# A transformer layer on one core: x loaded by pairs of blocks, first products by arrival, and experts chosen by a mask spread over the ranks

## The chip, the cores and the metric

One core of a Trainium2 chip runs the whole kernel. The metric is the device time of one execution in microseconds (us), the median of several runs. The engines are TensorE (PE), VectorE (DVE), ScalarE (ACT), GpSimd (POOL) and SyncE (SP), which issues the transfers. Each engine works through a list of jobs in order and waits on semaphores.

## What is computed

The input is x, 1024 rows of 256. With xn the layer norm of x, the result is x + attention(xn) + experts(xn).

```
Q, K = (xn @ Wq.T + bq, xn @ Wk.T + bk) * 16 ** -0.25      # 16 heads of 16
scores = Q K^T per head, causal; attn = softmax(scores); out = (attn V) @ Wo.T + bo
probs = softmax(xn @ Wr.T + br)                            # 8 experts
e, weight = argmax(probs), max(probs)
h = einsum("nd,erd->ner", xn, A)                           # rank 64
y = einsum("ner,eor->neo", h, B) / 64
result = x + out + y[n, e] * weight
```

All eight experts' h are computed for all rows; those of the experts not chosen are set to zero before the product with B.

## The kernel before

The 1024 rows are eight blocks of 128 (T), in two halves of four (HB). A single list, PLAN, gives PE's order of work, written out by a planner; the job lists of DVE, ACT, POOL and SP are derived from it. A word with a number in front repeats. `wN` are N products that only keep PE warm; `wk`, `wq`, `wv`, `wo`, `at`, `bt`, `wr` turn weights; `x0` to `x3` turn the normalised x (column block i % 2 of half i // 2); `kq0` to `kq7` are the products for keys and queries; `lt`, `lg`, `router`, `choice` belong to the router; `v0` to `v3` are the values; `h`, `ht`, `y` the experts. `mx` is one product whose maxima DVE takes, `m` turns a unit's maxima, `st` two heads' scores, `pv` the weighing with the values, `turn`, `hT`, `out` the way out. A unit is a group of four heads for one half of the rows; there are eight, with 192 mx, 96 st and 48 pv. A dot number (h0.0, h0.1) is a part of a fill, so that other work can stand between the parts.

**Precision.** Weights and xn are split into a rounded high half (ACT, `high_half`) and a low half (DVE, `low_half`), and a product has three terms for each of two column blocks: six matmuls (`product`). Keys and queries are split into three bf16 parts (`high_part`, `rest_of`, `middle_part`, `low_part`; items from 4 on by ACT and POOL in `late_parts` and `cut`), and SP copies the parts into k_stack and q_stack, six transfers of 128 KB for an item (`to_stack`). A unit's mx wait for the stacks that they read. Its first st waits for the row of maxima, which SP copies into q_stack (`maximum_rows`, `m_there`). SP also copies a row of ones into k_stack.

**The experts.** `h_part` makes h for one block of 128 rows, all 512 ranks of all experts: xnT is stationary and a_T moves. DVE multiplies by `onehot` into hm (`chosen_rows`). The fill `ht` turns hm, four transposes, ACT copies them to hmT, and y takes hmT as stationary and b_T as moving operand, four matmuls of 256 columns. h, ht and y go through the one bank misc, which m, turn, hT and out use too (`free_misc`).

**The opening.** SP loads x in two transfers of 512 KB, then Wk, Wq, four transfers of biases, Wr, br, Wv, A, bv, bo, B, the ones and Wo. DVE makes the statistics of the first half, ACT the root, DVE the scale and all four normalised blocks; POOL normalises the second half. kq0 waits for both halves of both column blocks of x. POOL adds bo to x when the plan says `bo`. Two banks hold mx products, so PE is at most two ahead of DVE (`mx_taken`).

## Time and profile before

| | |
|---|---|
| time, median of 3 runs | 207.79 us (207.54 to 207.97) |
| the profiled execution | 207.54 us, its span 205.8 us |
| granted clock of TensorE | 1.00 |
| PE, DVE, ACT, POOL busy | 93%, 70%, 52%, 23% of the span |
| moved by DMA | 11.13 MB |

The span is what the profiler saw, from the first instruction to the last; 1.74 us lie around it. A busy time counts an instruction from start to end, PE's ends are modelled. PE's busy time includes the warming products, which compute nothing.

### The profile page before, as it was taken

The numbers are of one execution on the slowest core, as the hardware profiler recorded it, in microseconds if no ns is written. First come the engines' busy times: TensorE is split into PE (matmuls) and PEld (weight loads), VectorE is DVE, ScalarE is ACT, GpSimd is POOL, SyncE is SP. The second block draws the span as 40 slices with busy tenths as digits, with TensorE's granted clock in tenths as the row PEclk, the third lists the DMA queues.
The fourth block names the chain that finished last, engine by engine and source line by source line (L and its number), as shares of the span: only waits on it lengthen the run. The fifth ranks groups of instructions, "written<-read, shape, count | busy, mean of one in ns | idle before, by whom it ended". The sixth has DMA issues, their size and how long they took to land.

```text
span 205.8 us, 3597 instructions
## 1 busy us (share of the span) xinstructions
PE 190.5 (93%) x1222; PEld 96.0 (47%) x1222; DVE 143.9 (70%) x439; ACT 106.9 (52%) x162; POOL 47.3 (23%) x80
## 2 busy tenths in 40 slices
PE   4896996989999999999999999999999999999982
PEld 1554765544454455543444334453454543354551
DVE  1788279999778977899777886686885954603232
ACT  2346343226433624457625784265564767686830
POOL 8113189241211183100121002200012100233220
PEclk9999999999999999999999999999999999999999
DMA  5897675350000074000000000000000000000112
GB/s 198 237 229 178 169 186 150 100 157 0 2 0 3 3 187 121 5 0 0 0 2 3 2 3 0 2 0 3 0 0 3 0 5 2 0 5 0 53 54 102
DMA packets 14132, 11.13 MB, mean 54 GB/s; under 512 B 4058, under 2 KB 14114, under 8 KB 14114
## 3 DMA queue, kind: packets, MB, share of 16 engines
q1 hardware_dynamic: 14114, 10.90, 19.3%
q8 instruction: 10, 0.16, 0.3%
q14 instruction: 8, 0.07, 0.1%
HBM read 3.42 MB, written 1.05 MB: 22 GB/s over the span
## 4 chain that ended last, share of the span: by engine, by line
PE 74%; DVE 16%; issue 3%; DMA 2%; ACT 2%; POOL 2%; POOLq 0%; DVEq 0%; ACTq 0%
PE bank L1091 18%; PE bank L979 15%; PE st L1070 15%; PE bank L962 7%; PE bank L848 6%; DVE masked L775 5%; PE st L848 4%; DVE pm L773 3%; PE bank L1055 3%; DMA x_sb<-in_L_attn_X 2%; PE bank L854 2%; PE bank L1017 2%; POOL xn_sb L479 1%; PE st L907 1%; PE st L854 1%
## 5 line engine op out<-in xcount | busy, mean ns | idle before, releaser
L631 ACT ACTIVATE prob<-st 128x1024 f32<-128x1024 f32 (+3 forms) x96 | 74.6, 810 | 46.9 <-PE st L1070 46.3
L775 DVE CUSTOM_DVE_ANT_0 masked<-bank,causal 128x128 bf16<-128x128 f32 (+3 forms) x128 | 59.8, 486 | 15.2 <-PE bank L979 14.3
L979 PE MATMUL bank<-k_stack,q_stack 96*128 96x512 bf16 (+3 forms) x192 | 56.2, 331 | 4.9 <-DVE pm L775 3.1
L773 DVE TENSOR_REDUCE pm<-bank 128x1 f32<-128x512 f32 x64 | 44.1, 689 | 9.5 <-PE bank L979 9.2
L487 POOL TENSOR_SCALAR_AFFINE_SELECT prob<-prob 128x512 f32<-128x512 f32 x32 | 20.3, 634 | 122.5 <-ACT prob L631 122.5
L1070 PE MATMUL st<-q_stack,k_stack 98*128 98x512 bf16 (+3 forms) x192 | 44.1, 327 | 0.0
L1091 PE MATMUL bank<-prob,v_aug 128*32 128x512 f32 (+3 forms) x400 | 40.9, 484 | 0.4 <-POOL prob L487 0.4
L979 PEld LDWEIGHTS bank<-k_stack,q_stack 96*128 96x128 bf16 x192 | 17.2, 96 | 47.0 <-DVE pm L775 22.4
L1070 PEld LDWEIGHTS st<-q_stack,k_stack 98*128 98x128 bf16 x192 | 16.4, 98 | 16.7 <-ACT prob L631 5.3
L962 PE MATMUL bank<-b_T,hmT 128*128 128x256 f32 x64 | 17.4, 386 | 0.0
L848 PE MATMUL bank<-a_T,xnT 128*128 128x512 f32 x48 | 16.6, 450 | 0.1
L1091 PEld LDWEIGHTS bank<-prob,v_aug 128*32 128x32 f32 x400 | 8.1, 108 | 13.7 <-issue 9.7
L962 PEld LDWEIGHTS bank<-b_T,hmT 128*128 128x128 f32 x64 | 11.3, 190 | 2.7 <-issue 0.8
L761 DVE SCALAR_TENSOR_TENSOR x_sb<-bank,wgt,x_sb 128x256 f32<-128x256 f32 x8 | 3.9, 484 | 9.8 <-PE bank L962 9.8
L775 DVE DVE_READ_ACCUMULATOR2_ANT pm<- 128x1 f32 x128 | 10.7, 83 | 0.0
L986 PE MATMUL bank<-ident_bf 128*128 128x512 bf16 x26 | 7.6, 440 | 2.8 <-POOL ident_bf L463 2.8
L848 PEld LDWEIGHTS bank<-a_T,xnT 128*128 128x128 f32 x48 | 8.4, 191 | 1.8 <-DVE x_sb L761 0.4
L501 POOL TENSOR_TENSOR parts<-rest,parts 128x512 bf16<-128x512 f32 x6 | 6.9, 1157 | 8.6 <-ACT parts L551 8.2
L825 DVE TENSOR_TENSOR x_sb<-bank,x_sb 128x512 f32<-128x512 f32 x7 | 4.8, 690 | 5.3 <-PE bank L1055 5.3
L529 ACT COPY hmT<-bank 128x512 f32<-128x512 f32 x8 | 4.7, 585 | 6.5 <-PE bank L854 6.4
L1055 PE MATMUL bank<-wo_T,headsT 128*128 128x256 f32 x28 | 7.4, 386 | 0.0
L604 ACT COPY early<-bank 128x512 f32<-128x512 f32 x7 | 4.1, 586 | 5.6 <-PE bank L1091 5.6
(124 smaller groups left out, 174.4 us busy)
## 6 DMA issues: line engine op xcount, KB each, us to landing
k_stack<-parts SPq DMA_DIRECT2D x24, 128.0 KB, 2.5
q_stack<-parts SPq DMA_DIRECT2D x24, 128.0 KB, 2.5
x_sb<-in_L_attn_X SPq DMA_DIRECT2D x2, 512.0 KB, 4.1
out_dram<-x_sb SPq DMA_DIRECT2D x4, 256.0 KB, 2.1
prob<-in_L_ffn_A SPq DMA_DIRECT2D x1, 512.0 KB, 4.4
prob<-in_L_ffn_B SPq DMA_DIRECT2D x2, 256.0 KB, 5.6
prob<-in_L_attn_Wk SPq DMA_DIRECT2D x1, 256.0 KB, 4.9
prob<-in_L_attn_Wq SPq DMA_DIRECT2D x1, 256.0 KB, 5.1
```

The costliest lines, as they stand in the source:

```text
L487: nc.gpsimd.affine_select(out=seen, in_=seen, compare_op=ALU.is_ge, fill=0.0, base=0, pattern=[[0, G], [1, P]], channel_multiplier=-1)\
L501: nc.gpsimd.tensor_tensor(parts[:, i % NPT, 2, :], rest[:, i % 2, :], parts[:, i % NPT, 1, :], ALU.subtract).then_inc(s_cut[i], 1)
L631: nc.scalar.activation(prob[:, s % NP, 2 * hp:2 * hp + 2, 0:w], st[hp][:, :, 0:w], ACT.Exp)\
L773: nc.vector.reduce_max(pm[:, u % 2, 0, h, b:b + 1], src[:, 0:w], AX.X).then_inc(mx_taken, 1)
L775: nc.vector.tensor_tensor_reduce(out=masked[:, i % 2, 0:w], in0=src[:, 0:w], in1=causal[:, HALF - w:HALF], scale=1.0, scalar=LOW, op0=ALU. ...
L848: last = nc.tensor.matmul(dst, stationary(a, k), moving(b, k), start=n == 0, stop=n == len(terms) - 1)
L962: last = nc.tensor.matmul(bank_of(at_fill[f])[:, 0:D], hmT[:, t % 2, q, :], b_T[:, q, :], start=q == 0, stop=q == ERC - 1)
L979: nc.tensor.matmul(mx_bank[i % 2][:, 0:w], stack["q"][0:KR, j, hh, (qb - HB * j) * P:(qb - HB * j + 1) * P], stack["k"][0:KR, k0 // HALF, ...
L986: nc.tensor.matmul(mx_bank[1][:], ident_bf[:], ident_bf[:].unsqueeze(1).broadcast_to([P, 4, P]), start=True, stop=True)
L1055: last = nc.tensor.matmul(out_bank(k)[:, b * D:(b + 1) * D], headsT[:, n % 2, q * P:(q + 1) * P], wo_T[:, c, :], start=True, stop=True)
L1070: last = nc.tensor.matmul(st[hp][:, h, 0:w], stack["k"][0:MR, kb // HB, hh, kb % HB * P:(kb % HB + 1) * P], stack["q"][0:MR, j, hh, HALF - ...
L1091: last = nc.tensor.matmul(to[h * VW:(h + 1) * VW, lo:hi], v_aug[:, kb, g * G + h, :], prob[:, s % NP, h, lo - q0:hi - q0], start=kb == 0, ...
```

## The change

The change has two parts, and the order of PE's work is written anew for both.

**The opening.** x comes in four transfers, one for a pair of blocks; Wk and Wq follow the second pair. The four bias transfers are issued by ACT before its first work. DVE takes the statistics by pairs; the scale is made for blocks 0 and 1, for 2 and 3, and for the second half. ACT normalises block 0, POOL block 1, DVE blocks 2 and 3, and PE turns each block when it is there. kq0 and kq1 are made by `first_product`: terms with the high half of x first, those with its low half last, each waiting for its own operand. The middle part of item 0 is made after the high part of item 1, both low parts after that, and the transfer of item 1's middle part is issued by ACT. The transfers of ones and Wo come behind the parts of items 0 and 1. bo is added ahead of the maxima, x2 is turned before at1, the first two maxima come right after kq2.

**The experts.** h is made with the ranks on the partitions: a_T is stationary and 512 rows of xnT move, so h0 to h3 are the four rank blocks of the first half, h4 to h7 those of the second. The choice (onehot, now expert by block) is turned by PE (`oh`), copied by ACT, and written to DRAM by SP (32 KB). From there SP copies each expert's row to the 64 partitions of its ranks, two transfers of 512 KB for each half of the rows (`mask`), into the tiles where h goes. DVE multiplies h by the mask in place. The fill ht, its copies, hm and hmT are gone. The second half's tile shares its memory with full and rest, so its mask waits for items 6 and 7 to be cut. On SP the first mask stands behind m0 and ahead of items 6 and 7, the second behind them and ahead of m1.

```diff
-        w10 wk0 w4 x0 x1 wq0 w4 kq0 kq1 w8 wr0 wv0 x3 at1 x2 bt1 kq2 kq3 v2 lt0 4mx lg0 2mx bo v0 mx router kq4.0 mx
-        choice kq4.1 kq4 mx wo0 mx v1 mx kq5.0 mx kq5.1 2mx kq5 2mx v3 2mx at0 m mx bt0 3mx h0.0 2mx h0.1 2mx h0 2mx st
-        ht0 2mx st mx st mx h1.0 mx h1.1 h1 st pv 2mx st m 2mx 2st h2.0 2mx h2.1 h2 2mx pv ht1 st mx st 2mx y0.0 y0.1
-        2mx y0.2 y0 mx pv ht2 2mx st mx h3.0 mx h3.1 2mx h3 st 2mx pv kq6.0 kq6.1 2mx kq6 2mx st mx kq7.0 2mx kq7.1 mx
...
-        out st pv turn 2st pv out 2st pv turn2 pv hT2 turn2 out hT2 out
+        w8 wk0 w2 x0 x1 wq0 kq0 kq1 w8 wv0 bo wr0 w8 x3 x2 at1 kq2 2mx kq3 kq4.0 2mx lt0 2mx kq4.1 2mx lg0 2mx v2 kq4
+        2mx bt1 2mx kq5.0 mx kq5.1 mx router mx choice kq5 mx v3 mx v1 wo0 m v0 mx oh mx at0 bt0 kq6.0 mx kq6.1 mx kq6
+        2mx st 5mx st mx st mx kq7.0 kq7.1 kq7 2mx pv 2mx h0.0 h0.1 2mx h0 mx st mask mx m 2mx h1.0 st mx h1.1 2mx h1
+        2mx st pv mx st 2mx 2st 2mx h2.0 2mx pv 2mx h2.1 mx h2 mx 2st mx h3.0 mx h3.1 mx st mx pv mx h3 mx pv mx st mx
...
-    dve_jobs = [("stats", (0,)), ("norm_x", (0,))]
+    dve_jobs = [("stats", (0,)), ("stats", (1,)), ("scale_x", (0,)), ("scale_x", (1,)), ("norm_x", ())]
     pool_jobs = []
     dma_jobs = []
 
-    dma_jobs += [("part", (i, n)) for n in range(3) for i in (0, 1)]
+    BY_ACT = (1, 1)
+    dma_jobs += [("part", (i, n)) for n in range(3) for i in (0, 1) if (i, n) != BY_ACT] + [("ones", 0)]
...
+        elif w == "oh":
+            dma_jobs += [("choice", 0), ("mask", 0)]
+        elif w == "mask":
+            dma_jobs.append(("mask", 1))
...
-    act_jobs = [("std", 0)]
+    dve_jobs[at + 1:at + 1] = [("scale_x", (2,))]
+
+    act_jobs = [("std", 0), ("std", 1), ("norm_x", 0)]
...
+                    elif i == 1:
+                        act_jobs += [("middle", 0), ("middle", 1), ("part", BY_ACT)]
...
-            sp.dma_start(x_sb[:, 0:HB, :], xin[:, 0:HB, :]).then_inc(l_x[0], 16)
-            sp.dma_start(x_sb[:, HB:T, :], xin[:, HB:T, :]).then_inc(l_x[1], 16)
-            for n, w in (("wk", Wk), ("wq", Wq)):
-                sp.dma_start(w_raw[n], w.rearrange("(a p) c -> p a c", p=P)).then_inc(l_w[n], 16)
-            for a in range(C):
-                for to, b in ((bias_k, bk), (bias_q, bq)):
-                    sp.dma_start(to[:, a:a + 1], b[a * P:(a + 1) * P].rearrange("(h d) -> d h", d=DH),
-                                 allow_slow_non_contiguous=True).then_inc(l_bkq, 16)
+            for q in range(T // 2):
+                sp.dma_start(x_sb[:, 2 * q:2 * q + 2, :], xin[:, 2 * q:2 * q + 2, :]).then_inc(l_x[q], 16)
+                if q == 1:
+                    for n, w in (("wk", Wk), ("wq", Wq)):
+                        sp.dma_start(w_raw[n], w.rearrange("(a p) c -> p a c", p=P)).then_inc(l_w[n], 16)
...
+            def choice_to_dram(_):
+                sp.wait_ge(choice_taken, 1)
+                sp.dma_start(chosen.rearrange("e j (t p) -> (e j t) p", p=P), choice_row[:]).then_inc(choice_out, 16)
+
+            def mask(j):
+
+                sp.wait_ge(choice_out, 16)
+                if j:
+                    sp.wait_ge(s_cut[6], 3)
+                    sp.wait_ge(s_cut[7], 3)
+                for e in range(2):
+                    sp.dma_start(hT_of[j][e * R:(e + 1) * R, :, :], chosen[e:E:2, j, :].unsqueeze(0)
+                                 .broadcast_to([R, ERC, HALF])).then_inc(s_mask[j], 16)
...
-            pool.wait_ge(s_norm, 2)
+            pool.wait_ge(s_norm, 1)
+            nc.gpsimd.tensor_scalar(xn_sb[:, 1, :], x_sb[:, 1, :], rstd[:, 1:2], nmr[:, 1:2], ALU.mult, ALU.add)\
+              .then_inc(s_xn_pool, 1)
+            pool.wait_ge(s_norm, 3)
...
-            def chosen_rows(t):
-                src = take(("h", t)).rearrange("p (e r) -> p e r", e=E)
-                if t >= 2:
-                    dve.wait_ge(filled, at_fill[("ht", t - 2)] + 1)
-                nc.vector.tensor_tensor(hm[:, t % 2, :].rearrange("p (e r) -> p e r", e=E), src,
-                                        onehot[:, t, :].unsqueeze(2).broadcast_to([P, E, R]), ALU.mult)\
-                  .then_inc(read_dve, 1)
+            def chosen_rows(i):
+                j, q = divmod(i, ERC)
+                rows = hT_of[j][:, q, :]
+                dve.wait_ge(s_mask[j], 32)
+                nc.vector.tensor_tensor(rows, take(("h", i)), rows, ALU.mult).then_inc(read_dve, 1)
...
+            def first_product(f):
+
+                w, c, j = kq_items[f[1]]
+                dst = fill(f)
+                wide, rows = w_T["w" + w], slice(j * HALF, (j + 1) * HALF)
+                own = split_fills.index(("w" + w, 0))
+                pe.wait_ge(s_high, own + 1)
+                for n, (a, k, b) in enumerate(((0, 0, 0), (0, 1, 0), (1, 0, 0), (1, 1, 0), (0, 0, 1), (0, 1, 1))):
+                    if a:
+                        read(("w" + w, 0))
+                    if b:
+                        read(("x", 2 * j + k))
+                    else:
+                        pe.wait_ge(s_high, split_fills.index(("x", 2 * j + k)) + 1)
+                    last = nc.tensor.matmul(dst, wide[a][:, k, c * P:(c + 1) * P], xnT[b][:, k, rows],
+                                            start=n == 0, stop=n == 5)
+                return last
...
-                t = f[1]
+                j, q = divmod(f[1], ERC)
                 per = 3 * C // PARTS_OF["h"]
                 if n == 0:
                     fill(f)
                     for c in range(C):
                         read(("at", c))
-                    read_x(t // HB)
-                return product(bank_of(at_fill[f]), lambda a, k: xnT[a][:, k, t * P:(t + 1) * P],
-                               lambda b, k: a_T[b][:, k, :], slice(n * per, (n + 1) * per))
+                    read_x(j)
+                return product(bank_of(at_fill[f]), lambda a, k: a_T[a][:, k, q * P:(q + 1) * P],
+                               lambda b, k: xnT[b][:, k, j * HALF:(j + 1) * HALF], slice(n * per, (n + 1) * per))
```


## Rows read from the trace of the kernel before

**Rows 1.** Busy time, share and instructions of each engine, from the page.
```profile
PE 190.5 (93%) x1222; PEld 96.0 (47%) x1222; DVE 143.9 (70%) x439; ACT 106.9 (52%) x162; POOL 47.3 (23%) x80
```

**Rows 2.** Stretches: start:end, length, busy time of each engine, clock, DMA, GB/s.
```profile
0.00:27.09 27.09, 21.27 (x132) 13.56 (x133) 15.57 (x41) 11.78 (x22) 8.96 (x28) 1.00 0.73 199
...
27.09:47.20 20.11, 16.70 (x101) 10.95 (x97) 18.46 (x71) 6.24 (x11) 12.25 (x15) 1.00 0.54 143
...
50.00:190.00 140.00, 138.18 (x881) 63.73 (x881) 102.76 (x309) 79.88 (x114) 23.60 (x34) 1.00 0.05 13
...
0.00:10.00 10.00, 6.64 (x31) 3.46 (x32) 4.45 (x18) 3.19 (x6) 4.87 (x22) 1.00 0.72 212
...
80.00:100.00 20.00, 19.24 (x122) 8.89 (x125) 18.08 (x52) 12.51 (x17) 1.27 (x2) 1.00 0.01 4
```

**Rows 3.** Groups by line and shape: busy us, mean ns, idle before.
```profile
L986 PE MATMUL bank<-ident_bf 128*128 128x512 bf16 x26 | 7.6, 440 | 2.8 <-POOL ident_bf L463 2.8
...
L854 PE MATMUL bank<-ident,hm 128*128 128x128 f32 x32 | 5.0, 278 | 0.0
```

**Rows 4.** The chain of waits: its shares by line, and one piece of it.
```profile
by line: PE bank L1091 17.6%; PE bank L979 15.4%; PE st L1070 14.7%; PE bank L962 7.1%; PE bank L848 6.2%; DVE masked L775 5.0%; PE st L848 3.7%; DVE pm L773 3.2%; issue 3.2%; PE bank L1055 2.6%; DMA x_sb<-in_L_attn_X 1.8%; PE bank L854 1.7
...
39.35 0.60 DVE masked L775
```

**Rows 5.** Timeline of the opening: start, length, engine, operation, idle before.
```profile
2.90 0.69 SPq L408 DMA_DIRECT2D bias_k<-in_L_attn_bk  x1
...
4.46 1.41 DVE L658 BATCH_NORM_STATS2 stats<-x_sb 128x6 f32<-128x256 f32 x4 [4.46 <-DMA x_sb<-in_L_attn_X]
...
5.90 0.38 DVE L661 BATCH_NORM_AGGREGATE mv<-stats 128x2 f32<-128x6 f32 x4
...
7.06 1.38 DVE L680 TENSOR_SCALAR xn_sb<-x_sb,rstd,nmr 128x256 f32<-128x256 f32 x4
...
10.21 2.90 SPq L421 DMA_DIRECT2D k_stack<-ones_row  x1
...
11.24 1.63 PE L848 MATMUL st<-xnT,wk_T 128*128 128x512 f32 x6 [0.35 <-DVE xnT L690]
...
13.63 3.21 SPq L432 DMA_DIRECT2D k_stack<-parts  x3
...
14.77 2.59 POOL L479 TENSOR_SCALAR xn_sb<-x_sb,rstd,nmr 128x256 f32<-128x256 f32 x4 [9.01 <-DVE nmr L673]
...
19.33 0.68 DVE L690 TENSOR_TENSOR a_T<-st,a_T 128x512 fp32r<-128x512 f32 x1
...
20.86 1.62 PE L848 MATMUL st<-xnT,wk_T 128*128 128x512 f32 x6 [1.49 <-DVE xnT L690]
...
22.07 0.60 SPq L432 DMA_DIRECT2D q_stack<-parts  x1
...
27.36 0.29 DVE L775 CUSTOM_DVE_ANT_0 masked<-bank,causal 128x128 bf16<-128x128 f32 x1 [0.74 <-PE bank L979]
```

**Rows 6.** DMA issues: tile, queue, count, KB each, median us to landing.
```profile
k_stack<-parts SPq DMA_DIRECT2D x24, 128.0 KB, 2.5
...
prob<-in_L_attn_Wk SPq DMA_DIRECT2D x1, 256.0 KB, 4.9
```

**Rows 7.** Timeline of item 7, from its copies to SP's last issue.
```profile
73.73 0.69 ACT L559 ACTIVATE full<-bank,half_bq 128x512 f32<-128x512 f32 x1 [1.86 <-PE bank L848]
...
77.08 1.16 POOL L501 TENSOR_TENSOR parts<-rest,parts 128x512 bf16<-128x512 f32 x1
...
75.03 3.86 SPq L432 DMA_DIRECT2D q_stack<-parts  x6
```

**Rows 8.** Timeline of the choice on DVE and POOL beside it.
```profile
33.39 0.21 DVE L732 TENSOR_TENSOR cand<-ex,r 128x64 f32<-128x64 f32 x1
...
33.50 1.16 POOL L509 TENSOR_TENSOR rest<-full,parts 128x512 f32<-128x512 f32 x1
...
33.64 1.10 DVE L733 TENSOR_TENSOR cand<-cand,prio 128x64 f32<-128x64 f32 x1
```

More of the change, by code:

```diff
@@ L374, in layer_kernel @@
         s_ex = sem("s_ex")
+        s_choice = sem("s_choice")
+        choice_turned = sem("choice_turned")
+        choice_taken = sem("choice_taken")
+        choice_out = sem("choice_out")
+        s_mask = [sem(f"s_mask{j}") for j in range(2)]
         dve_chain = sem("dve_chain")
@@ L439, in maximum_rows @@
                              mrow[:, u % 2, :]).then_inc(m_there[u], 16)
+            def choice_to_dram(_):
[9 more added lines that the diff above has]
+                                 .broadcast_to([R, ERC, HALF])).then_inc(s_mask[j], 16)
             for what, i in dma_jobs:
-                {"part": to_stack, "m": maximum_rows}[what](i)
+                {"choice": choice_to_dram, "mask": mask, "part": to_stack, "ones": ones_and_wo, "m": maximum_rows}[what](i)
             for k in range(2 * NQ):
@@ L884, in do_fill @@
                     c, j = i % 2, i // 2
-                    pe.wait_ge(s_xn1 if j else s_xn, HB)
-                    turn(f, [(xn_sb[:, t, c * P:(c + 1) * P], P) for t in range(j * HB, (j + 1) * HB)])
+                    dst = fill(f)
+                    for t in range(HB):
+                        if j:
+                            pe.wait_ge(s_xn1, t + 1)
+                        elif t < 2:
+                            pe.wait_ge((s_xn_act, s_xn_pool)[t], 1)
+                        else:
+                            pe.wait_ge(s_xn, t - 1)
+                        last = nc.tensor.transpose(dst[:, t * P:(t + 1) * P], xn_sb[:, j * HB + t, c * P:(c + 1) * P],
+                                                   ident[:])
+                    last.then_inc(filled, 1)
                 elif what == "wr":
@@ L896, in do_fill @@
                              for q in (2 * i, 2 * i + 1) for a in range(C)])
+                elif what == "kq" and i < 2:
+                    first_product(f).then_inc(filled, 1)
                 elif what == "kq":
@@ L956, in y_part @@
                     fill(f)
-                    read(("ht", t))
+                    for q in range(ERC):
+                        read(("h", t // HB * ERC + q))
                     read(("bt", 0))
@@ L1095, in _ @@
             for what, k in pe_jobs:
-                if what in ("bo", "choice", "router"):
+                if what in ("bo", "choice", "router", "mask"):
                     continue
```

142 lines of the change are left out of this document (86 added, 56 removed).

## The prediction

> **What bounds the kernel now.** I read the page's shares first, then the stretches, then the chain of waits and the timeline of the opening. PE is busy 93% of the span, DVE 70%, ACT 52% [rows 1]. The stretches [rows 2] split the span: up to the first maximum product at 27.09 us PE is busy 21.27 of 27.09 us, and 7.57 us of that are the 26 warming products [rows 3], so it loses 13.4 us; from there to 47.20 us it idles 3.4 us, while DVE is busy 18.46 of 20.11 us; in the 140 us after 50 it idles only 1.8 us. DVE is still nearly full from 80 to 100 us, 18.08 of 20. So two prices exist: a microsecond of PE work taken out after 50 us is nearly a microsecond of time, as long as DVE keeps up, and before 47 us what counts is how early PE gets real work and how early DVE gets its first maximum. The chain by line agrees: it is made of PE's products, and the turning of the masked rows (PE bank L854) is 1.7% of it, 3.5 us [rows 4].
>
> **The experts.** Removed: eight fills ht, each four transposes on PE, 32 in all [rows 3], and their eight copies on ACT. The products of h keep their number and width (six of 512 columns, only the operands change sides), y too and DVE's multiplication still reads one PSUM bank and one SBUF tile of 128x512; I cost these at nothing. ACT is half idle, so its copies bring nothing either. On PE the eight batches are the 3.5 us of the chain, 0.44 each. Low bound 1.75: four of the eight lie before 100 us, where DVE may set the pace anyway [rows 2]. High bound 5.0, the busy time of the 32 [rows 3]. I take 3.5. Added on PE is one transpose of 64 columns, 0.28 us alone at most [rows 3], about 0.15 in the stream.
>
> **The mask's way.** The choice goes PE, ACT, out to DRAM, and comes back as two transfers of 512 KB for each half. The first half's mask is needed by DVE at h0. In the new order 21 maxima stand between kq5 and h0; widths and the four fills v3, v1, v0, at0 and the choice make some 15.5 us of DVE work. SP reaches the choice about 7 us after kq5 (a kq item needs 5.2 us from its fill to its last issue: 73.73 to 78.89 [rows 7]), the store and return take about 2.5, as a stack transfer does [rows 6], and 1 MB lands as Wk did behind 1 MB of x, 4.9 us after its issue [rows 6]: 14.4 to 15.5. Hidden, with no room to spare. The second mask stands on SP ahead of m1, the transfer that lets unit 1's scores start (st8). Queued behind it: m1, and behind st8 all of PE, and DVE two maxima later. From kq7 the mask is issued after 5.2 us, its two issues take 1.2, and m1 behind 1 MB lands 4.9 later: 11.3 us. Between kq7 and st8 stand 18 maxima (nine of full width at the 0.60 us that one takes of the chain [rows 4], nine narrower by their width: 8.0 us), h0, h1 and the split of the maxima, 9.7 us of DVE work. Stall 1.6 if DVE were never held up; with PE's own work of about 10 us interleaved, I take 0.8. Bounds: 0, and 3.6 if the 1 MB takes 4.9 us by itself (the 212 GB/s of the first 10 us [rows 2]) and 2 more to land.
>
> **The opening up to kq2.** Stage by stage, from rows 5. The second pair of x lands no earlier than the 512 KB did (4.46), but the statistics left are a pair's, half of 1.41 and 0.38: 5.4. The scale is there at 6.1, two blocks on DVE (0.35 each), the others on ACT and POOL beside it: 6.8 instead of 8.44. Transposes, copies and subtractions as before, but the first product starts with the rounded halves and only its last two of six terms need the low half of x: kq0 ends about 9.7 instead of 12.87, kq1 at 10.9. The second half gains less, since its statistics (1.8 us) still stand behind the low half of wq on DVE, until 12.0, and then the rest of kq0 (0.75): POOL starts at 13.15 instead of 14.77. It takes 2.59 us again. x2 now comes before at1, one subtraction of 0.68 earlier. kq2 therefore starts at about 18.65 instead of 20.86 and ends at 20.3 instead of 22.48. Real PE work up to that point was 9.1 us, now 8.65 (bt1, a batch of 0.44, comes later). Lost before: 22.48 - 9.1 = 13.4. Lost after: 11.65. Gain 1.75; bounds 0.5 (only x2's place and part of the scale) and 2.5.
>
> **The first maximum.** It needs all parts of items 0 and 1. SP is the limit: twelve issues from 13.63 to 22.67, and a transfer lands 2.5 us after its issue [rows 5, 6]. Now they start at 10.5, one pair (1.25 us) is issued by ACT, and the row of ones (2.90) and wo stand behind them: 10.5 + 3.2 + 1.9 + 1.25 + 0.6 + 0.6 = 18.1, landed 20.6, just when kq2 ends. DVE's first maximum starts at about 21 instead of 27.36. From kq2's end to st0 PE has 21.4 us of work, DVE from there 19.4, so DVE no longer sets the pace alone; of the 3.4 us idle I leave 1.5. Gain 1.9; bounds 0 and 3.4. The four bias transfers moved to ACT (0.6 to 0.7 us each [rows 5]) hold ACT to about 3.4 us, and its table load follows until 4.7; the first square root is wanted at 5.1 or later, so they cost nothing; without that cover each would cost its 0.6.
>
> Here the row speaks for giving issues to a second engine: the issues alone are 9.0 us. The Trainium skill, "DMA: Bandwidth & Descriptors", section "Issuing engines are not separate DMA queues", speaks against: issuing from several engines saves only the sequencer's time, usually small beside the transfer. By it the pair on ACT would bring nothing and the sum would be about 1 us higher; by the row it is 1.25 us of the wait.
>
> **The choice.** DVE's product of cand and prio took 1.10 us where cand from ex took 0.21 at the same size, and it ran beside POOL's subtraction at 33.50 [rows 8]; 33.64 to 34.74 against 33.50 to 34.66. In the new order bo is added far ahead of it, and POOL should be idle between item 4 and item 5. That can give up to 1.3 us of DVE work back; bounds 0 and 1.3, I take 0.6 since DVE sets only part of the pace.
>
> The Trainium skill, "SBUF — State Buffer", section "Who interferes with whom", says that a DVE instruction with two SBUF inputs contends with a GpSimd one that reads SBUF, and the trace agrees (1.10 us against 0.21). Its rule would leave the new multiplication by the mask free of this, since one of its inputs is in PSUM.
>
> **Sum.** -3.5 + 0.15 - 1.75 - 1.9 - 0.6 + 0.8 = -6.8 us. The profiled execution took 207.54 us (span 205.8 and 1.74 around it), which is 0.25 below the median of the runs. 207.54 - 6.8 = 200.74, at the median's level 201.0 us.
>
> **Rivals.**
> A, the forecast: both gains come, 199.5 to 203.0. For it: PE's 1.8 us of idle in 140 us, and SP's row of issues. Chance 0.58.
> B, a mask is late: the masks collide with the stack parts, or the 1 MB takes 7 us or more, h0 or st8 waits 3 to 6 us instead of 0.8: 203 to 206. For it: both margins above are about nil. Chance 0.15.
> C, the opening gives next to nothing, since DVE still sets the pace up to st0 and on to 100 us (its work has not become less), and PE's gain turns into waits for maxima: -3.5 + 0.15 - 0.5 + 0.8 = -3.05, or 204.7; with half of it 203.4. Chance 0.11.
> D, all goes at the good bounds of the opening (2.5, 3.4, 1.3) and no mask waits: -10.5, 197.3; with part of it 198 to 199.5. Chance 0.05.
> E, slower. The masks are copies of a few rows to many partitions, and the one replicated source in the trace, the row of ones, held SP 2.90 us for 64 rows of 1 KB [rows 5], 45 ns a row. Two masks of 256 rows each at that price are 23 us on SP ahead of m1; it would land at 5.2 + 23 + 2.5 = 31 us after kq7, the stall is 21, and the time 221 us. It decides from a stall of 7.6 us, or 14 ns a row. Against it: stack parts take 0.60 us for 128 rows, 5 ns a row [rows 6, 7], and the ones were issued while the loads filled the queue. Chance 0.08.
> F, no difference: B and C together, by some 3.7 + 3 us, end within 0.2% (0.4 us, about what the measurement can tell from no change). Chance 0.03.
>
> The skill's page on DMA, section "Why a DMA increments its semaphore by 16 and not by 1", has an issue use the largest count of engines up to 16 that divides the outer sizes of both sides: two for the ones, sixteen for a mask of 64 partitions. By that rule E's price does not carry over; no row here shows it for a mask.
>
> Faster 0.89, same 0.03, slower 0.08. The range: 198.5 to 205.0 leaves out the best of D, the worse part of B, E and F, about 0.2; A's own range is 199.5 to 203.0.
>
> **What would show it.** Right: no PE work of turning hm; kq2's products start near 18.7 us; DVE's first maximum near 21; PE idle between there and st0 below 2.5 us; cand times prio near 0.2 us; the stretch after 50 us still with PE idle below 3 us. Wrong: PE waiting at the first score of unit 1 or DVE at the first multiplication by the mask for more than 2 us; SP's issues of a mask longer than 2 us each; the first maximum later than 23 us; or DVE as the releaser of PE in more than 5 us of the second quarter.

## The result, and the profile after

The changed kernel takes 206.65 us (median of 11 runs, 204.63 to 209.55) against 207.97 us (11 runs, 207.54 to 208.78) for the kernel before: ratio 0.9907, interval 0.9884 to 0.993, or 1.9 us less. The forecast was 6.8 us less, 201.0 us with a range up to 205.0. One of the eleven runs, 209.55 us, fell in a slower state and is not in the ratio, which is therefore not the quotient of the two medians. The profiled execution took 207.27 us (span 205.5).

Page of the changed kernel: busy time, the clock granted to PE in 40 slices of 5.1 us and the DMA engines' busy share beside it, the chain by line, and two rows of the DMA issues.
```profile
PE 190.2 (93%) x1191; PEld 95.2 (46%) x1191; DVE 143.0 (70%) x439; ACT 103.7 (50%) x157; POOL 48.5 (24%) x81
...
PEclk9999999999996699999999999999999999999999
DMA  4988667638993000000000000000000000000113
...
PE bank L1179 17%; PE bank L1059 16%; PE st L1158 16%; PE bank L1042 7%; PE bank L901 6%; PE st L901 5%; DMA q_stack<-mrow 4%; PE bank L1143 3%; DVE masked L828 3%; DMA prob<-in_L_attn_Wk 3%; PE bank L1066 2%; PE st L1006 1%; PE bank L1105 1%; PE st L907 1%; PE st L946 1%
...
hT_first<-chosen SPq DMA_DIRECT2D x2, 512.0 KB, 6.9
by_rank<-chosen SPq DMA_DIRECT2D x2, 512.0 KB, 7.8
```
PE's busy time is 0.3 us below [rows 1], though the 32 transposes are gone. Two things on this page stand out against before: a transfer of a few rows of maxima (`q_stack<-mrow`, m) is 4% of the chain, 8 us, and in slices 13 and 14 the granted clock drops to 0.6, where it was 1.00 throughout before. They are one event. Timeline of SP, and of PE around unit 1's first score:
```profile
51.86 3.81 SPq L443 DMA_DIRECT2D q_stack<-parts  x6
55.80 1.28 SPq L470 DMA_DIRECT2D by_rank<-chosen  x2
57.12 129.18 SPq L456 DMA_DIRECT2D q_stack<-mrow  x7
```
```profile
61.45 0.28 PE L1158 MATMUL st<-q_stack,k_stack 98*128 98x128 bf16 x2
64.94 1.03 PE L1158 MATMUL st<-q_stack,k_stack 98*128 98x512 bf16 x2 [3.22 <-DMA q_stack<-mrow]
```
and DVE's first maximum behind it:
```profile
66.44 0.69 DVE L826 TENSOR_REDUCE pm<-bank 128x1 f32<-128x512 f32 x1 [4.15 <-PE bank L1059]
```
m1 is issued at 57.12 behind the second mask and lands 7.77 us later; PE waits 3.22 us for it, and DVE, which has no maxima to take meanwhile, sits idle for 4.15 us. The stretches around it:
```profile
50.00:57.00 7.00, 6.39 (x36) 2.87 (x34) 5.30 (x18) 2.22 (x5) 3.57 (x5) 1.00 1.12 233
57.00:60.00 3.00, 2.62 (x15) 1.15 (x17) 2.71 (x10) 0.81 (x2) 0.00 (x0) 1.00 1.12 184
...
61.75:65.00 3.25, 0.06 (x1) 0.06 (x2) 0.54 (x3) 0.38 (x1) 0.63 (x1) 0.73 0.57 115
65.00:67.00 2.00, 2.00 (x6) 1.03 (x6) 0.56 (x1) 0.99 (x1) 0.00 (x0) 0.50 0.00 0
67.00:70.00 3.00, 3.00 (x15) 0.89 (x13) 1.83 (x7) 0.04 (x1) 0.00 (x0) 0.50 0.03 5
70.00:73.00 3.00, 3.00 (x14) 1.47 (x13) 2.99 (x8) 0.76 (x1) 0.00 (x0) 0.98 0.01 3
```
After the idle stretch PE runs at a granted clock of 0.50, its lower level, up to 70 us. And from 50 to 60 us, before and after m1 is issued, the DMA engines' share is at its top, 1.12: stack parts of items 6 and 7 and the second mask are ahead of m1. The first mask was in time: DVE's first multiplication by it, at 54.27, waited for no transfer.

The opening, timeline of PE, then of SP, then of DVE (to be held against [rows 5]):
```profile
7.19 1.12 PE L931 MATMUL st<-ident,prob 128*128 128x128 f32 x4 [0.82 <-DMA prob<-in_L_attn_Wk]
...
8.95 1.91 PE L946 MATMUL st<-ident,xn_sb 128*128 128x128 f32 x8
...
11.37 1.94 PE L1006 MATMUL st<-xnT,wk_T 128*128 128x512 f32 x6
...
21.66 1.62 PE L901 MATMUL st<-xnT,wk_T 128*128 128x512 f32 x6 [0.91 <-DVE xnT L744]
23.40 0.27 PE L1059 MATMUL bank<-k_stack,q_stack 96*128 96x128 bf16 x2
```
```profile
14.06 2.00 SPq L443 DMA_DIRECT2D k_stack<-parts  x3
```
```profile
24.71 0.28 DVE L828 CUSTOM_DVE_ANT_0 masked<-bank,causal 128x128 bf16<-128x128 f32 x1
```
In this execution kq2 starts at 21.66 us, later than the 20.86 before, and DVE's first maximum at 24.71 instead of 27.36. The transposes of Wk start at 7.19, 0.46 later than before, and run slowly (below).

The choice, timeline of DVE and of POOL beside it (to be held against [rows 8]):
```profile
38.76 0.57 DVE L787 TENSOR_TENSOR cand<-cand,prio 128x64 f32<-128x64 f32 x1
...
39.61 1.02 DVE L790 TENSOR_TENSOR onehot<-cand,r 128x64 f32<-128x64 f32 x1
```
```profile
38.63 0.61 POOL L550 CAST parts<-by_rank 128x512 bf16<-128x512 f32 x1
39.32 1.16 POOL L538 TENSOR_TENSOR parts<-by_rank,parts 128x512 bf16<-128x512 f32 x1
```
The forecast had POOL idle here, and it was not. The product of cand and prio fell from 1.10 to 0.57 us, now beside a cast of POOL, and the comparison that makes onehot took 1.02 us beside POOL's subtraction. The new layout of onehot is not the reason: with the opening alone, which keeps the old layout, that comparison took 0.95 us beside the same subtraction, and with the experts alone, in the new layout, 0.43.

### The profile page after: what moved, and what is told of

The parts are those of the page before. It is cut to its first block, busy times and chain, and to the rows that moved or that the text cites. A ratio compares the mean times of both kernels' runs of the same rounds, so it can differ in the third digit from the quotient of the medians.

```text
span 205.5 us, 3538 instructions
## 1 busy us (share of the span) xinstructions
PE 190.2 (93%) x1191; PEld 95.2 (46%) x1191; DVE 143.0 (70%) x439; ACT 103.7 (50%) x157; POOL 48.5 (24%) x81
## 4 chain that ended last, share of the span: by engine, by line
PE 80%; DMA 6%; DVE 5%; issue 3%; POOL 2%; SPq 1%; ACT 1%; POOLq 0%
PE bank L1179 17%; PE bank L1059 16%; PE st L1158 16%; PE bank L1042 7%; PE bank L901 6%; PE st L901 5%; DMA q_stack<-mrow 4%; PE bank L1143 3%; DVE masked L828 3%; DMA prob<-in_L_attn_Wk 3%; PE bank L1066 2%; PE st L1006 1%; PE bank L1105 1%; PE st L907 1%; PE st L946 1%
## 5 line engine op out<-in xcount | busy, mean ns | idle before, releaser
L1059 PE MATMUL bank<-k_stack,q_stack 96*128 96x512 bf16 (+3 forms) x192 | 57.3, 338 | 2.7 <-DVE pm L826 1.2
L901 PE MATMUL bank<-xnT,a_T 128*128 128x512 f32 x48 | 17.4, 465 | 0.0
L1066 PE MATMUL bank<-ident_bf 128*128 128x512 bf16 x26 | 8.5, 477 | 2.8 <-POOL ident_bf L495 2.8
L901 PEld LDWEIGHTS bank<-xnT,a_T 128*128 128x128 f32 x48 | 8.9, 201 | 2.2 <-issue 0.6
L1042 PE MATMUL bank<-b_T,hT_first 128*128 128x256 f32 x32 | 8.9, 384 | 0.0
L1042 PE MATMUL bank<-b_T,by_rank 128*128 128x256 f32 x32 | 8.5, 384 | 0.0
L546 POOL TENSOR_TENSOR by_rank<-by_rank,parts 128x512 f32<-128x512 f32 x4 | 4.7, 1166 | 13.1 <-ACT by_rank L614 13.1
L538 POOL TENSOR_TENSOR parts<-by_rank,parts 128x512 bf16<-128x512 f32 x6 | 7.0, 1159 | 2.0 <-ACT parts L606 1.7
L901 PE MATMUL st<-wv_T,xnT 128*128 128x256 f32 x48 | 6.6, 289 | 0.1
```

Of the source, the lines that this page charges most:

```text
L538: nc.gpsimd.tensor_tensor(parts[:, i % NPT, 2, :], rest[:, i % 2, :], parts[:, i % NPT, 1, :], ALU.subtract).then_inc(s_cut[i], 1)
L901: last = nc.tensor.matmul(dst, stationary(a, k), moving(b, k), start=n == 0, stop=n == len(terms) - 1)
L1042: last = nc.tensor.matmul(bank_of(at_fill[f])[:, 0:D], hT_of[t // HB][:, q, t % HB * P:(t % HB + 1) * P], b_T[:, q, :], start=q == 0, stop ...
L1059: nc.tensor.matmul(mx_bank[i % 2][:, 0:w], stack["q"][0:KR, j, hh, (qb - HB * j) * P:(qb - HB * j + 1) * P], stack["k"][0:KR, k0 // HALF, ...
L1066: nc.tensor.matmul(mx_bank[1][:], ident_bf[:], ident_bf[:].unsqueeze(1).broadcast_to([P, 4, P]), start=True, stop=True)
```

## The experiments

Twelve kernels ran. To compare them I give each ratio to the kernel before as measured beside it (208.35, 208.09, 208.37 or 207.96 us), and turn it into us by 208. On this scale the change is worth -1.9. Each ratio's interval is some 0.2 to 0.6% to either side, so 0.4 to 1.2 us. A trace shows one execution, and executions of one kernel differ by some 2 us here. The theories were: M, the second mask ahead of m1 cost the gain; W, PE started late and slowly, since Wk came late and the warming products ended before it; T, the stack parts of the opening are held by what the transfer engines move before them, not by SP's issues; C, rival C of the prediction.

**m1 ahead of the mask:**
```diff
-        2mx st 5mx st mx st mx kq7.0 kq7.1 kq7 2mx pv 2mx h0.0 h0.1 2mx h0 mx st mask mx m 2mx h1.0 st mx h1.1 2mx h1
+        2mx st 5mx st mx st mx kq7.0 kq7.1 kq7 2mx pv 2mx h0.0 h0.1 2mx h0 mx st mx m mask 2mx h1.0 st mx h1.1 2mx h1
```


> The changed kernel with SP's transfer of unit 1's maxima ahead of the second mask instead of behind it. Theory M: the stall of 3.2 us at unit 1's first score goes, and with it the half clock of TensorE from 65 to 70 us: 5 to 6 us less than the changed kernel, 200.5 to 202. Rival: DVE sets the pace in this stretch anyway and the gain is 1 to 2 us, 205 or more; or the stall moves to the next transfer on SP.


Measured 200.73 us, ratio 0.9651 (0.9619 to 0.9682), -7.3 us. SP's timeline now has m1 first:
```profile
56.63 0.68 SPq L456 DMA_DIRECT2D q_stack<-mrow  x1
57.44 1.30 SPq L470 DMA_DIRECT2D by_rank<-chosen  x2
```
and PE goes from unit 0 to unit 1 (four products of st in one row) without a wait; its opening stands above that:
```profile
20.12 1.63 PE L901 MATMUL st<-xnT,wk_T 128*128 128x512 f32 x6 [0.80 <-DVE xnT L744]
24.13 0.27 PE L1059 MATMUL bank<-k_stack,q_stack 96*128 96x128 bf16 x2 [2.38 <-DMA q_stack<-parts]
...
62.15 0.71 PE L1158 MATMUL st<-q_stack,k_stack 98*128 98x128 bf16 x4
```
One word moved brings 5.3 us by the ratios (5.9 by the medians). M holds. The rows of the opening show a new wait, 2.38 us for the last stack part, issued at 18.24 and landed 5.76 us later. This is the trace of the longest of the six executions, 202.92 us; the other five took 200.41 to 200.79.

**A longer warm-up** (W):
```diff
-        w8 wk0 w2 x0 x1 wq0 kq0 kq1 w8 wv0 bo wr0 w8 x3 x2 at1 kq2 2mx kq3 kq4.0 2mx lt0 2mx kq4.1 2mx lg0 2mx v2 kq4
+        w14 wk0 w2 x0 x1 wq0 kq0 kq1 w8 wv0 bo wr0 w8 x3 x2 at1 kq2 2mx kq3 kq4.0 2mx lt0 2mx kq4.1 2mx lg0 2mx v2 kq4
```


> The changed kernel with 14 warming products at the start instead of 8, which bridge the wait for Wk. Theory W: Wk's transposes take 273 ns instead of 421, x's too, kq0 ends some 1.5 us earlier, and the time is 1 to 2 us below the changed kernel, 205. Rival: the opening is set by the transfers and DVE, no difference from 206.65.


Measured 206.92 us, ratio 0.9925 (0.99 to 0.995), the same as the changed kernel. In the trace the mechanism is there: the transposes take 273 ns instead of 428 and kq2 starts at 20.21 instead of 21.66. The time doesn't show it. The trace shows where the gain goes:
```profile
64.23 1.03 PE L1158 MATMUL st<-q_stack,k_stack 98*128 98x512 bf16 x2 [4.07 <-DMA q_stack<-mrow]
```
PE is ready for unit 1's first score 1.56 us earlier than in the changed kernel, but m1 lets it start only 0.71 earlier, and PE waits 4.07 us instead of 3.22. So W does not explain the missing 5 us; what slow transposes cost by themselves this run can't show, since the late m1 hides most of it.

**The opening alone** (the new opening up to bt0; from there the old experts in turns with their transposes, and their old order; the cut is against the changed kernel):
```diff
-        2mx bt1 2mx kq5.0 mx kq5.1 mx router mx choice kq5 mx v3 mx v1 wo0 m v0 mx oh mx at0 bt0 kq6.0 mx kq6.1 mx kq6
+        2mx bt1 2mx kq5.0 mx kq5.1 mx router mx choice kq5 mx v3 mx v1 wo0 m v0 2mx at0 bt0 mx h0.0 2mx h0.1 2mx h0 2mx
+        st ht0 2mx st mx st mx h1.0 mx h1.1 h1 st pv 2mx st m 2mx 2st h2.0 2mx h2.1 h2 2mx pv ht1 st mx st 2mx y0.0 y0.1
...
```


> Only the opening, with the old experts (ht, hm, hmT) and the old order after bt0. The forecast's terms say 3.6 to 4.2 us less than before, about 204. Theory W: x by pairs with the biases on ACT lets Wk land at 7.15 us, and the two warming products fewer end before it, so PE starts the opening at half pace: then next to no gain, 207 to 208.5, and Wk's transposes take 421 ns and not 273.


Measured 206.68 us, ratio 0.9923 (0.9902 to 0.9944), -1.6 us. That is neither the forecast's 204 nor W's 207 to 208.5, and Wk's transposes took 280 ns, not W's 421. kq2 starts at 19.34, and the first maximum product waits 1.24 us for stack parts, until 22.20.

**The experts alone** (the mask in place of the turns, with the old opening; the cut is against the changed kernel):
```diff
-        w8 wk0 w2 x0 x1 wq0 kq0 kq1 w8 wv0 bo wr0 w8 x3 x2 at1 kq2 2mx kq3 kq4.0 2mx lt0 2mx kq4.1 2mx lg0 2mx v2 kq4
-        2mx bt1 2mx kq5.0 mx kq5.1 mx router mx choice kq5 mx v3 mx v1 wo0 m v0 mx oh mx at0 bt0 kq6.0 mx kq6.1 mx kq6
+        w10 wk0 w4 x0 x1 wq0 w4 kq0 kq1 w8 wr0 wv0 x3 at1 x2 bt1 kq2 kq3 v2 lt0 4mx lg0 2mx bo v0 mx router kq4.0 mx
+        choice kq4.1 kq4 mx wo0 mx v1 mx kq5.0 mx kq5.1 2mx kq5 2mx v3 2mx at0 m mx oh mx bt0 mx kq6.0 mx kq6.1 mx kq6
```


> Only the experts by the mask, with the old opening up to the first unit's maxima and the changed order after. Theory M: no ht brings 3.5 us, but the first score of unit 1 waits for its row of maxima behind the 1 MB of the second mask (3 us), and PE falls to half clock after it (2 us or more), so the sum is -3.5 + 0.15 + 3.2 + 2.6, or 2.5 slower: 207 to 211. Rival: the wait is a slip of the new opening only, and the experts alone bring 3 to 4 us: 204.


Measured 209.44 us, ratio 1.0059 (1.0037 to 1.0081): 1.2 us slower than before. PE's timeline has the same event:
```profile
66.88 1.04 PE L1102 MATMUL st<-q_stack,k_stack 98*128 98x512 bf16 x2 [3.30 <-DMA q_stack<-mrow]
```

**The experts alone, m1 first.** The kernel is the experts alone, with the one word moved as in the first experiment.


> The experts alone on the old opening, as the run before it, but with unit 1's maxima ahead of the second mask on SP. Theory M: the wait of unit 1's first score and the half clock after it go, 5 to 6 us less than the 209.4 of the experts alone: 203.5 to 205, that is 3.5 to 4.5 us below the kernel before, the 3.35 us of the forecast for the experts. Rival: with the old opening something else holds the stretch and it stays above 206.


Measured 204.69 us, ratio 0.9831 (0.98 to 0.9862), -3.5 us: what the forecast gave the experts without their waits (-3.35). The misplaced mask costs 4.7 us here, 5.3 with the new opening.

**The stall kept, PE kept busy in it** (15 idle products between unit 0's last and unit 1's first score):
```diff
-        2mx st pv mx st 2mx 2st 2mx h2.0 2mx pv 2mx h2.1 mx h2 mx 2st mx h3.0 mx h3.1 mx st mx pv mx h3 mx pv mx st mx
+        2mx st pv mx st 2mx st keep15 st 2mx h2.0 2mx pv 2mx h2.1 mx h2 mx 2st mx h3.0 mx h3.1 mx st mx pv mx h3 mx pv mx st mx
...
+            def keep(n):
+                read(("h", 1))
+                for _ in range(n):
+                    nc.tensor.matmul(misc[:], ident_bf[:], ident_bf[:].unsqueeze(1).broadcast_to([P, 4, P]),
+                                     start=True, stop=True)
```


> The changed kernel with 15 products that compute nothing between unit 0's last score and unit 1's first (about 3.2 us, as long as the wait there). The transfer of unit 1's maxima stays late, only PE is not idle while it waits. If the half clock after the wait is a cost of its own, it goes: granted clock 1.00 from 65 to 70 us and 2 to 3 us less than the changed kernel, 204 to 204.5. Rival: the products delay PE and the slow stretch stays or moves, 206.5 to 208.


Measured 205.63 us, ratio 0.9861 (0.9831 to 0.9892), -2.9 us: 1.0 less than the changed kernel, where 2 to 3 were expected. PE's timeline, then the stretches:
```profile
61.32 3.40 PE L1074 MATMUL bank<-ident_bf 128*128 128x512 bf16 x15
64.94 0.60 PE L1166 MATMUL st<-q_stack,k_stack 98*128 98x512 bf16 x2 [0.21 <-DMA q_stack<-mrow]
```
```profile
62.00:66.00 4.00, 3.79 (x19) 1.70 (x17) 0.25 (x3) 0.42 (x1) 0.61 (x1) 1.00 0.42 84
66.00:68.00 2.00, 1.76 (x13) 0.44 (x11) 1.99 (x5) 0.60 (x1) 0.00 (x0) 1.00 0.03 8
```
The score starts at the same 64.94 us, now at clock 1.00 and in 0.60 us instead of 1.03. By the ratios the lost clock is 1.0 of the 5.3 us, give or take half a microsecond or more; in the two traces it is 1.7 (the table below).

**B's two loads behind the stack parts** (T; on top of m1 first):
```diff
-            for a in range(C):
-                sp.dma_start(b_raw[:, a], B[:, a * P:(a + 1) * P, :].rearrange("e p r -> p e r"))\
-                  .then_inc(l_w["b"], 16)
             def to_stack(k):
...
                 sp.dma_start(w_raw["wo"], Wo.rearrange("(a p) c -> p a c", p=P)).then_inc(l_w["wo"], 16)
+                for a in range(C):
+                    sp.dma_start(b_raw[:, a], B[:, a * P:(a + 1) * P, :].rearrange("e p r -> p e r"))\
+                      .then_inc(l_w["b"], 16)
```


> Unit 1's maxima ahead of the second mask, and B's two loads (512 KB in pieces of 256 bytes) behind the stack parts of items 0 and 1 instead of ahead of them. Theory T: the opening is held by the transfers' throughput, not by SP's issues; the last part was issued at 18.2 us and landed at 24.0. Without B ahead it lands about 2 us earlier, the first maximum starts near 22 instead of 24, and the time is 1 to 2 us below 200.7. Rival S: SP's issues or DVE set it, the time stays within 0.4 us of 200.7.


Measured 201.0 us, ratio 0.9664 (0.9633 to 0.9695). Without these 512 KB ahead of them the parts are there in time, and the first maximum product follows kq2 without a wait, at 21.93. The median is that of m1 first, so the gain that T expected isn't there:
```profile
21.93 0.29 PE L1059 MATMUL bank<-k_stack,q_stack 96*128 96x128 bf16 x2
```
Nor does T follow from the traces as a rule. From its issue, the last part of items 0 and 1 took 3.2 to 3.3 us in the three traces with B behind it. With B ahead it took 3.0 (the changed kernel), 3.3 (kept busy), 3.5 (w14, without any wait) and in the others 4.3 to 5.8. So B's loads in front may cost up to some 2.5 us, and in three traces the part came as fast as without them.

**The four biases back on SP** (m1 first kept); they are issued behind the loads of x, and no longer by ACT:
```diff
+            for a in range(C):
+                for to, b in ((bias_k, bk), (bias_q, bq)):
+                    sp.dma_start(to[:, a:a + 1], b[a * P:(a + 1) * P].rearrange("(h d) -> d h", d=DH),
+                                  allow_slow_non_contiguous=True).then_inc(l_bkq, 16)
...
-            for a in range(C):
-                for to, b in ((bias_k, bk), (bias_q, bq)):
-                    act.dma_start(to[:, a:a + 1], b[a * P:(a + 1) * P].rearrange("(h d) -> d h", d=DH),
-                                  allow_slow_non_contiguous=True).then_inc(l_bkq, 16)
```


> Unit 1's maxima ahead of the second mask, and the four bias transfers issued by SP behind x, Wk and Wq as before the change, instead of by ACT at the start. Theory: their 512 packets of 4 bytes run between those of x and Wk and delay Wk from 6.73 to 7.2 us; on SP behind them Wk lands at 6.3 or earlier and the time is 0.5 to 1 us below 200.7. Rival: Wk is late for another reason, no difference or slower by the 2.5 us that SP then issues later, with ACT's first root earlier.


Measured 202.78 us, ratio 0.9747 (0.971 to 0.9784), 2.0 us slower than with m1 first alone. Timeline of PE:
```profile
23.86 0.37 PE L1059 MATMUL bank<-k_stack,q_stack 96*128 96x128 bf16 x2 [2.95 <-DMA q_stack<-parts]
24.09 2.90 PE L901 MATMUL st<-xnT,wq_T 128*128 128x512 f32 x6
```
Though kq2 started at 19.29, 0.8 earlier than in the first experiment, PE waited 2.95 us for the stack parts, and kq3 behind the wait took 2.90 us instead of 1.63. The granted clock had fallen, as it did after the wait for m1 in the changed kernel:
```profile
24.00:27.00 3.00, 3.00 (x9) 2.38 (x8) 0.51 (x4) 0.00 (x0) 0.30 (x1) 0.50 0.58 111
```
This trace too is of the longest of the kernel's six executions (204.03); three took 201.59 to 202.02. The last part was issued at 19.15, 0.9 us later than with m1 first.

**Both mends of the opening** (B late and w14 on top of m1 first; and on top of the opening alone). The edits are those above, put together.


> Unit 1's maxima ahead of the second mask, B behind the stack parts, and 14 warming products at the start, so that none of PE's three long waits is left idle. Theory: the single executions of the version without the warming products lie in two groups, near 200.5 and above 202.7, because PE's wait for Wk sometimes leaves the clock at half; with the wait bridged the high group goes and the median is 200 or just below. Rival: the groups come from elsewhere and stay.

> The opening alone with the old experts, B's loads behind the stack parts of items 0 and 1 and 14 warming products at the start. Theory T: the opening alone brings 1.7 us and not 4.2 because the first maximum waits 1.2 us and more for its parts behind B's loads and PE may start at half clock; so mended it is 1 to 2 us below 206.7, 205. Rival: DVE sets the pace from the first maximum to the first score anyway, and it stays at 206.2 to 206.9.


Measured 201.45 us, ratio 0.9679 (0.9648 to 0.971), and 206.1 us, ratio 0.9897 (0.9871 to 0.9923). The first was expected at 200 or below, the second at 205. With the wait for the stack parts gone (PE still waits 0.9 us before kq2) the opening alone is worth -2.1 us, 0.5 more than without, which is inside the intervals. Its stretches (those of before after 50 us stand in [rows 2]):
```profile
22.00:50.00 28.00, 26.63 (x172) 16.82 (x171) 24.18 (x89) 12.53 (x20) 10.33 (x12) 1.00 0.54 137
50.00:190.00 140.00, 138.18 (x890) 63.45 (x889) 101.36 (x304) 80.13 (x114) 22.96 (x33) 1.00 0.05 13
```
From 50 to 190 us it is what it was, 138.18 us of PE work; from 22 to 50 us PE did 26.63 us of work instead of 24.59 in the kernel before, about the gain by the ratio; the span of this trace is 1.4 us shorter than before.

**What holds m1 back.** First the second mask at half its size, still ahead of m1 (the other half of unit 1's mask is left as it was in the buffer):
```diff
-                for e in range(2):
+                for e in range(2 - j):
                     sp.dma_start(hT_of[j][e * R:(e + 1) * R, :, :], chosen[e:E:2, j, :].unsqueeze(0)
                                  .broadcast_to([R, ERC, HALF])).then_inc(s_mask[j], 16)
```


> The changed kernel, with only the first of the two transfers of the second mask (512 KB instead of 1 MB; the other 64 rows of each block keep what was in the buffer, so half of unit 1's expert rows are multiplied by other values). m1 still stands behind it. Two readings of m1's late landing. By bytes: the mask's 1 MB fills the transfer engines ahead of m1, and half of it is gone; m1 is issued 0.65 us earlier, at about 56.5, and lands about 3.9 us later instead of 7.8, at 60.4, before the first score of unit 1 is wanted (61.7): no stall of PE there, no half clock after it, and the time is that of the kernel with m1 first, 200.3 to 201.5. By a fixed delay of a transfer that copies a few rows to many partitions: m1 lands 7 us or more after its issue, at 63.5 or later, PE stalls 2 us or more, and the time stays at 204 to 206.


Then the whole mask, issued by ACT instead of SP:
```diff
-        elif w == "mask":
-            dma_jobs.append(("mask", 1))
...
+        elif w == "mask":
+            act_jobs.append(("mask", 1))
```


> The changed kernel with its plan unchanged, but the two transfers of the second mask are issued by ACT, just ahead of its copy of m1's rows, and SP issues m1 alone. So m1 is issued at about 57.5 us, some 0.4 later than in the changed kernel, when both transfers of the mask are already issued, but on another engine's queue. If the queue is what holds m1 (transfers of one queue go in order, those of two queues share the engines), m1 lands within 3 to 4 us, at about 61, the stall at unit 1's first score is below 0.5 us, and the time 200.5 to 202. If the engines work off what was given to them first whatever queue it came from, m1 lands at 64.5 to 65.5 as before, the stall is 3 us and the time 206 to 207.5.


Half the mask: 202.44 us (4 runs, 201.53 to 204.04), ratio 0.9743 (0.9684 to 0.9801). Its timeline of SP, its wait on PE, and its stretch after the wait:
```profile
54.73 0.61 SPq L470 DMA_DIRECT2D by_rank<-chosen  x1
55.38 21.81 SPq L456 DMA_DIRECT2D q_stack<-mrow  x2
```
```profile
62.11 0.60 PE L1158 MATMUL st<-q_stack,k_stack 98*128 98x512 bf16 x2 [1.47 <-DMA q_stack<-mrow]
```
```profile
61.50:65.00 3.50, 2.65 (x16) 1.01 (x16) 2.02 (x5) 1.02 (x1) 0.27 (x1) 1.00 0.00 0
```
m1 landed 6.68 us after its issue, between the 3.9 and the 7 or more of the two readings, so neither is right as written. From the mask's first issue to m1's landing it is 7.33 us against 9.09 in the changed kernel: 512 KB are worth 1.76 us, and twice that leaves 5.6 us that no size of the mask explains. The traces tell what they are. Where nothing is ahead of it, the row of maxima of unit 0 or 2 lands 2.0 to 2.2 us after its issue, in every run. In the five kernels with m1 first, where the stack parts of items 6 and 7 are ahead of it and no mask, m1 takes 4.7 to 5.9 us. Those parts themselves take 4.3 to 7.5 us to land there, where [rows 6] had 2.5. So it is a backlog and not a fixed delay: 2 us of its own, some 3 to 4 for what stands ahead of the second mask, the rest for the mask. The wait was halved to 1.47 us, the clock stayed at 1.00, and 3.4 of the 5.3 us came back.

The mask on ACT: 205.97 us, ratio 0.9908 (0.9875 to 0.9941), the time of the changed kernel. Timeline of ACT, then of SP, then of PE:
```profile
53.98 1.46 ACTq L630 DMA_DIRECT2D by_rank<-chosen  x2
```
```profile
56.09 24.08 SPq L456 DMA_DIRECT2D q_stack<-mrow  x2
```
```profile
64.23 0.60 PE L1166 MATMUL st<-q_stack,k_stack 98*128 98x512 bf16 x2 [2.37 <-DMA q_stack<-mrow]
```
On SP's queue only stack parts were ahead of m1, and it still landed 8.09 us after its issue (the mask's two transfers 9.0 in the mean). Taking the mask off its queue didn't let it pass. The second reading holds in substance, with a wait of 2.4 us where 3 were expected; PE had lost another 1.20 us before, at 56.12, since ACT issued the mask before it copied m1's rows. The Trainium skill, "DMA: Bandwidth & Descriptors", section "Issuing engines are not separate DMA queues", says that transfers started by different engines run on the same 16 DMA engines; the trace agrees.

**The same moments in every trace.** In us from the start of the span; the last column is the time from unit 1's first score to the end.

| kernel | first maximum product | first score | unit 1's first score | end | from there |
|---|---|---|---|---|---|
| before | 27.09 | 47.23 | 58.69 | 205.8 | 147.1 |
| opening alone | 22.20 | 46.11 | 57.56 | 204.7 | 147.1 |
| opening alone, B late, w14 | 21.92 | 45.78 | 57.22 | 204.4 | 147.1 |
| experts alone | 26.97 | 46.80 | 66.88 | 207.5 | 140.6 |
| experts alone, m1 first | 27.18 | 46.31 | 62.99 | 201.9 | 138.9 |
| the changed kernel | 23.40 | 45.00 | 64.94 | 205.5 | 140.6 |
| w14 | 21.84 | 43.45 | 64.23 | 204.1 | 139.9 |
| PE kept busy | 23.17 | 44.77 | 64.94 | 203.8 | 138.9 |
| mask on ACT | 22.24 | 43.82 | 64.23 | 203.9 | 139.7 |
| half the mask | 22.31 | 43.91 | 62.11 | 201.0 | 138.9 |
| m1 first | 24.13 | 45.73 | 62.27 | 201.2 | 138.9 |
| m1 first, B late | 21.93 | 43.49 | 60.31 | 199.2 | 138.9 |
| m1 first, B late, w14 | 21.93 | 43.98 | 60.54 | 199.4 | 138.9 |

In the new order everything from unit 1's first score on takes 138.9 us in the six kernels in which the granted clock does not fall around that score. The four in which it did (the two at 140.6, w14, and the mask on ACT) need 0.8 to 1.7 more, which is the price of the clock.

## Why the prediction was wrong

**The step that failed** is the price of the second mask ahead of m1, the term "+0.8, bounds 0 and 3.6". It was worked out as a queue of one: SP's issues (5.2 us after kq7, and 1.2 for the mask, both as forecast), then 4.9 us for 1 MB. Measured from m1's own issue it was 7.77 us. Two things were left out. The transfer engines were still full with the twelve stack parts of kq6 and kq7 (128 KB each) behind the first mask, which the forecast counted as issues on SP and not as bytes. And the clock was priced at nothing. The stall, 3.2 us, even lay within the bounds, but the table gives it another 1.7 us for the clock: 4.9 us in the profiled execution, beside 5.3 by the ratios. With half the mask the wait of 1.47 us costs its length and no more: from unit 1's first score on this kernel takes the same 138.9 us. And where the opening comes out earlier the wait grows (4.07 us with w14), so part of what the opening gains is lost again at m1.

**Rival B** named the mechanism and gave it 203 to 206 us and 0.15. The time is 0.65 above that. At the wait that was measured, 3.2 us, B's own reckoning gives 203.4, since it too had nothing for the clock; with the table's 1.7 us it is 205.1. My two margins "about nil" were a reason to give it more, and the decision between an order with the mask first and one with m1 first could be read from the plan before any run.

**The rest of the sum** holds better than its parts. Without the mask's term it is -7.6 us; with m1 first -7.3 was measured. The experts' term, -3.35, measured -3.5 by itself.

**The opening** was given -4.25 with the choice. Alone it measured -1.6, and -2.1 with its waits mended; on top of the new experts it is worth -3.7 with m1 first (0.9651 against 0.9831) and -3.2 without (0.9907 against 1.0059). So rival C describes the opening with the old experts' order, where the work saved ahead of 50 us is all that comes back, and the forecast the one with the new order. The table shows where the difference arises. The mended opening brings the first maximum product forward by about 5.2 us in both orders. At the first score 1.5 of them are left with the old order (47.23 to 45.78) and 2.8 with the new one (46.31 to 43.49), and behind the first score nothing more is lost: 158.6 us with the old experts, 155.5 to 155.7 with the new ones and m1 first, whatever the opening. In the old order 28 maxima and h0 stand ahead of the first score, in the new one 25 and item 6. Which of these it is no run showed, since none changed the experts' order by itself.

**Its steps, one by one.** Wk: kq0's end at 9.7 us left no room for it; its transposes started at 6.73 before and 7.19 after. Where they started earliest, at 6.46 with the biases on SP, kq0 ended at 10.61. The trace with m1 first has kq0 start at 9.62 although Wk's transposes started at 7.33, so most of kq0's delay to 11.37 in the changed kernel's profile is the slow transposes. kq2: forecast 18.65, measured 21.66 in this execution, 20.12 with m1 first and 19.34 with the opening alone. The limit of the first maximum: I took SP's issues and the 2.5 us of [rows 6], and let the row speak for a second issuing engine. It is half right. With the biases back on SP the last part was issued 0.9 us later and the time was 2.0 us longer, so issues do count. But the last part landed 3.0 to 5.8 us after its issue, not 2.5, and that decides when the first maximum starts. In the new order that start goes through to the end: with m1 first the span ends 177.1 us after the first maximum product, with B late 177.3, though one starts at 24.13 and the other at 21.93. That the medians of the two kernels agree all the same fits the times of the five shorter executions of m1 first, which leave no room for a wait of 2.4 us; they were not traced.

**The choice**: predicted near 0.2 us for cand times prio, measured 0.57, and the comparison behind it takes 1.02 us beside POOL's subtraction, where it took 0.38 before. The long operation moved on by two, and the two together take 1.59 us instead of 1.48: of the term of 0.6 us nothing came.

**Rival E**, 45 ns a row for the mask's issue, did not come true: the second mask's issues took 0.62 us each.

**The better kernel** is the changed one with m1 ahead of the second mask: 200.73 us, -7.3 against before. It has little to spare: m1 lands 0.9 us before the score that needs it in the first experiment's trace, and with B late PE waits 0.1 us for it. The mends of the opening add nothing that can be measured (0.9664 and 0.9679 against 0.9651).

**Still open**: why the old order loses more of an early first maximum on the way to the first score than the new one; why the last stack part of the opening lands so unevenly; and what the slow transposes cost by themselves.

## What to carry to other kernels

Before a large transfer is put ahead of a small one that an engine waits for, count the bytes already in the transfer engines when it is issued, not only the issues on its queue, and put the small one first: moving the large one to another engine's queue did not help, one word in the order did. Price a wait on the engine that sets the time by its length, and by the clock as well if it is long enough (here 1.5 us did not cost it, 2.4 us once did and once did not, 3 us and more did each time). Measure between fixed moments of the traces, such as a unit's first score and the end, since a single execution's opening moves its total by 2 us. And when a mixed change brings less than its sum, run each part alone and once with the suspected collision taken away: here one part alone was slower than before, and with one word moved it was 3.5 us faster.
